# Node biases as a weight row, the encoder's weights loaded and centred by themselves, and VectorE's checks split, in the prologue of a graph network kernel

## The chip, the cores and the metric

The kernel runs on one core of a Trainium2 chip. The metric is the time of one execution on the device, in microseconds (us), as the median of several runs. The core has five engines with queues of their own: TensorE (PE in the rows, PEld for its weight loads), VectorE (DVE), ScalarE (ACT), GpSimd (POOL) and SyncE (SP), which only issues transfers. They meet through semaphores.

## The reference, cut to what matters

A graph has 3,125 nodes with 16 features and 103,125 directed edges with 8 features. Nodes and edges are encoded to 64 features each; two rounds of message passing follow; a decoder and two SAGE convolutions end it.

```python
def _mlp(x, w0, b0, w1, b1):
    return jax.nn.silu(x @ w0 + b0) @ w1 + b1
n = _ln(_mlp(node_feat, node_enc_w0, ..., node_enc_b1), node_enc_g, node_enc_beta)
e = _ln(_mlp(edge_feat, edge_enc_w0, ..., edge_enc_b1), edge_enc_g, edge_enc_beta)
for s in range(S):                                   # S = 2
    ce = jnp.concatenate([e, n[senders], n[receivers]], axis=-1)
    e = e + _ln(_mlp(ce, edge_blk_w0[s], ...), ...)
    agg = jax.ops.segment_sum(e, receivers, num_segments=num_nodes)
    n = n + _ln(_mlp(jnp.concatenate([n, agg], axis=-1), node_blk_w0[s], ...), ...)
return _mlp(n, dec_w0, dec_b0, dec_w1, dec_b1)
```

`_ln` is a layer norm over the 64 features. Around this stand `x = _layernorm(x + gnn(x))` and `x = _layernorm(x + sage(x))`, where a SAGE convolution takes the mean over a node's edges.

## The kernel before

Edges are cut into 101 chunks of 1,024 (8 tiles of 128), nodes into 25 tiles in 7 blocks (`TILES_OF`: 4, 4, 4, 4, 4, 2, 3). There are four stages in time.

**Prologue.** Weights arrive in one packed array (`packed`, 128 x 1,977 words, one transfer on SP's queue). The second weight matrix of every MLP, and its bias row, are centred by VectorE (the mean over the 64 output features is taken off: `centre_weights`), so that the layer norm needs no mean. The nodes are encoded in four batches (`BATCHES`: blocks 0 and 1, 2 and 3, 4 and 5, 6). For each block, TensorE makes the first product (`first_product`, L958), ScalarE the silu (`hidden`, L734), TensorE the second product, whose bias comes from a product of a row of ones with the bias row (L966) ahead of one product per tile (L968), ScalarE the squares (`squares`, L741), VectorE the variance and the inverse root (`encode`, L1519 and L1500 to L1505) and the scaled rows z (L1526); then TensorE turns z back (`turn_back`, L977), ScalarE adds gain and offset (`nodes`, L748), TensorE multiplies by the sender and receiver weights (`tables`, L986), and ScalarE moves the result to SBUF (L754). SP writes each batch to `send_tab` in device memory (L476). TensorE's order over the stages is fixed by hand: group g holds the tables of batch g-3, the turns of g-2, the second products of g-1, the first products of g. Between its parts of the encoder, VectorE checks the graph (that receivers are sorted and close together): `find_bases`, `relative_rows`, `keep_bases`, `find_spans`, `find_runs`, `find_gaps`, and `decide` writes a flag; `edge_weights` spreads the centred edge weights. In the run here the flag takes the `Else` branch of every engine.

**Pass 0 and pass 1.** Both go over all chunks. For each tile, GpSimd issues one indirect DMA that gathers 128 rows of the senders' table (`gather_deep`, L660): 8 per chunk, into a ring of four chunks. TensorE turns the gathered rows (L1135), adds the receivers' part (L1144) and the edges' (L1156), and makes the second product (L1102). GpSimd waits only for the table to be stored, and for TensorE to have used the chunk four back. While chunks run, the nodes of finished blocks go through their own MLP, spread over the chunks (`node_step`, seven blocks a pass): its bias product is L1038, its second product L1041. Pass 1 gathers from `send_tab[1]`, which needs the node steps of pass 0.

**Tail.** The last block's node steps of pass 1, then both SAGE convolutions as products with stored pair counts (`weigh`, L1266), a last layer norm, and the output.

Of the kernel before, what the change touches and what calls it, by code (L numbers as in the profile page):

```python
# [8 lines left out]
D = 64  # L9
# [3 lines left out]
P = 128  # L13
# [51 lines left out]
PIECES = ([(f"w1_{s}", P, D) for s in range(3)] + [(f"nw1_{s}", D, D) for s in range(3)] +  # L65
          [(f"b1_{s}", 1, D) for s in range(3)] + [(f"nb1_{s}", 1, D) for s in range(3)] +
          [(f"w_a{s}", P, D) for s in range(2)] + [("enc_w0", 2 * D_EDGE, P)] +
          [(f"w_e{s}", P, P) for s in range(2)] + [(f"w_sr{s}", D, 2 * D) for s in range(2)] +
          [(f"w_n{s}", D + 1, D) for s in range(2)] + [("nenc_w0", D_NODE, D), ("dec_w0", D, D), ("dec_w1", D, D_NODE)] +
# [4 lines left out]
          [(f"{n}{s}", D, 1) for n in ("nb0_", "ngam", "nbet") for s in range(3)] +  # L74
          [("dec_b0", D, 1), ("s_b1", D_SAGE, 1), ("win_row", WROWS, 1), ("late_row", P, TILES_OF[-1])])
PACKED = sum(c for _, _, c in PIECES)


def build(nc, I, out):
# [4 lines left out]
    with ctx:  # L84
# [57 lines left out]
        centred = packed[:, 0:12 * D].rearrange("p (m d) -> p m d", d=D)  # L142
        w_a_both = packed[:, 12 * D:14 * D].rearrange("p (s d) -> p s d", d=D)
# [14 lines left out]
        row_mean = sb("row_mean", [P, 12])  # L158
# [45 lines left out]
        def part(words, dt=f32, rows=P):  # L204
# [56 lines left out]
                   for w in (words[:, 4 * HALF:4 * HALF + GROUP * HPAIRS // 2], pair_words)]  # L261
# [18 lines left out]
        st = sems("st", "packed_in x_in rows_in later_in consts ident chain rel_ready biases biasrow_in mm prepared "  # L280
                        "flag_ready sent pool_set ready rows_out src_in")
        CENTRED, DIAG, SPANS, FOLDED = 1, 2, 3, 4
# [168 lines left out]
        def _(sp):  # L451
            sp.dma_start(packed[:, :], I["packed"]).then_inc(st["packed_in"], 16)
            sp.dma_start(dst_rows_i[:, :], I["dst_rows"]).then_inc(st["rows_in"], 16)
            sp.dma_start(dst_em_i, I["dst_em"]).then_inc(st["later_in"], 16)
# [12 lines left out]
            sp.wait_ge(st["biases"], 1)  # L467
            sp.dma_start(bias_dram.rearrange("(a s) t d -> a s t d", a=1), b1_part[:, :, :, :]).then_inc(st["sent"], 16)
            sp.wait_ge(st["sent"], 16)
            for t in range(TILES):  # L470
                sp.dma_start(b1_rows_all[:, :, t, :], bias_dram.rearrange("s a d -> a s d")).then_inc(st["biasrow_in"], 16)
            sp.wait_ge(st["rel_ready"], 1)
# [248 lines left out]
        def _(act):  # L721
# [3 lines left out]
            act.wait_ge(st["packed_in"], 16)  # L725
            act.wait_ge(st["consts"], 1)

# [204 lines left out]
            encode()  # L932
            act.wait_ge(st["flag_ready"], 1)
# [15 lines left out]
        def _(pe):  # L949
# [3 lines left out]
            def encode():  # L953
# [7 lines left out]
                def second_product(b):  # L961
# [18 lines left out]
                def tables(b):  # L980
                    n = TILES_OF[b]
                    pe.wait_ge(nb["n"], b + 1)
# [7 lines left out]
                pe.wait_ge(st["packed_in"], 16)  # L990
# [29 lines left out]
            def node_step(p, g, b, j):  # L1020
# [15 lines left out]
                if j == 1:  # L1036
                    pe.wait_ge(nb["h"], i + 1)
                    mm(ps_node[:, 0:n * D], ones[0:1, :], bc(centred[0:1, 10 + p:11 + p, :], [1, n, D]),  # L1038
                       start=True, stop=False)
                    for t in range(n):  # L1040
                        last = mm(ps_node[:, t * D:(t + 1) * D], hn2[0][0:D, t * P:(t + 1) * P], nw1[1 + p][:, :],  # L1041
                                  start=False, stop=t == n - 1)
                    last.then_inc(nb["y"], 1)
# [296 lines left out]
            pe.wait_ge(st["biasrow_in"], 16 * TILES)  # L1340
# [20 lines left out]
        def _(dve):  # L1361
# [10 lines left out]
            for t in sq_buf:  # L1372
                v.memset(t[:, :, D:D + 1], EPS)
            for t in sqn2:
# [6 lines left out]

# [703 lines left out]
```

## Time and profile before

| | us |
|---|---|
| median of three runs | 2277.84 |
| lowest and highest of the three | 2272.98, 2283.78 |
| the profiled execution, its own time | 2277.09 |
| its span (first to last instruction) | 2275.3 |
| busy PE, PEld | 1961.0, 1233.3 |
| busy DVE, POOL, ACT | 1565.1, 1559.2, 701.5 |

The shares are means over stages with different limits, so what a change is worth has to be read where it stands. Times in the rows further down count from the start of the span.

### The profile page before, as it was taken

The page shows a single profiled execution, that of the slowest core. Times are in us where ns is not written, and L with a number is a line of the kernel's source. Part 1 is how long each engine was busy: PE and PEld are TensorE (multiplying, and loading weights), DVE is VectorE, ACT ScalarE, POOL GpSimd, SP SyncE. Part 2 cuts the span into 40 slices and gives each one's busy share as a digit, 9 for nine tenths or more (in the row PEclk, how much of TensorE's full clock was granted, in tenths as well). Part 3 has the DMA queues.
Part 4 walks back from the last instruction along what each step waited for, and adds up shares of the span by engine and source line. Part 5 has one row for each costly group of instructions (what it writes and reads, how often), then busy time and mean ns, then how long its engine had stood idle before and what let it go on. Part 6 is the DMA issues. An engine that isn't in the chain of part 4 may idle for free. (4 is left out here: it accounts for less than half of the span.)

```text
span 2275.3 us, 45196 instructions
## 1 busy us (share of the span) xinstructions
PE 1961.0 (86%) x13510; PEld 1233.3 (54%) x13510; DVE 1565.1 (69%) x6142; ACT 701.5 (31%) x1231; POOL 1559.2 (69%) x1623
## 2 busy tenths in 40 slices
PE   8699999999899999899687787887888888798696
PEld 5365566666566566566344444544445544444366
DVE  5576666767667677667698778777678777777532
ACT  2233333333333333333133333332233232333210
POOL 1677777777777777777677777777777777777100
PEclk9999998999999999999798788797788787888687
DMA  2333333333333333332344433343334344333455
GB/s 70 85 90 86 82 85 82 85 91 87 79 92 84 81 93 84 81 90 79 95 135 109 108 101 102 105 105 101 100 97 112 100 103 102 102 89 82 172 220 218
DMA packets 192478, 231.34 MB, mean 102 GB/s; under 512 B 101886, under 2 KB 113279, under 8 KB 190803
## 3 DMA queue, kind: packets, MB, share of 16 engines
q1 hardware_dynamic: 134114, 173.03, 22.6%
q0 software_dynamic: 51584, 52.93, 13.0%
q10 hardware_dynamic: 6528, 2.41, 0.5%
q8 instruction: 113, 1.85, 0.3%
q14 instruction: 139, 1.13, 0.1%
HBM read 174.99 MB, written 53.23 MB: 100 GB/s over the span
## 5 line engine op out<-in xcount | busy, mean ns | idle before, releaser
L660 POOL DMA_INDIRECT arena<-send_tab,src_all x796 | 764.7, 961 | 305.1 <-issue 246.7
L660 POOL DMA_INDIRECT more_slots<-send_tab,src_all x784 | 753.2, 961 | 239.1 <-issue 238.8
L853 ACT ACTIVATE arena<-ps_pre,packed 128x512 f32<-128x512 f32 x303 | 208.3, 687 | 846.0 <-PE ps_pre L1156 509.7
L1177 PEld LDWEIGHTS ps_seg<-arena 128*64 128x64 f32 x4848 | 290.6, 148 | 186.3 <-issue 177.6
L1700 DVE TENSOR_REDUCE var_buf<-arena 128x8 f32<-128x520 f32 x303 | 209.0, 691 | 261.8 <-ACT arena L858 261.7
L1102 PE MATMUL ps_y<-w_bd,arena 128*128 128x128 f32 x2424 | 387.7, 308 | 0.0
L1102 PEld LDWEIGHTS ps_y<-w_bd,arena 128*128 128x128 f32 x2424 | 326.0, 209 | 77.1 <-issue 77.1
L1177 PE MATMUL ps_seg<-arena 128*64 128x38 f32 x4848 | 327.0, 239 | 4.5 <-DVE agg L1731 4.5
L858 ACT ACTIVATE arena<-ps_y 128x512 f32<-128x512 f32 x303 | 180.9, 597 | 418.7 <-PE ps_y L1102 408.7
L1654 DVE TENSOR_SCALAR arena<-arena 128x500 bf16<-128x500 f16 x808 | 283.3, 355 | 34.7 <-PE ps_zt L1084 17.3
L1156 PE MATMUL ps_pre<-arena,packed 128*128 128x512 f32 x404 | 266.1, 745 | 3.0 <-ACT arena L864 3.0
L1705 DVE TENSOR_TENSOR arena<-ps_y,rstd_buf 128x512 f32<-128x512 f32 x303 | 200.1, 687 | 7.0
L1731 DVE TENSOR_TENSOR agg<-agg,ps_seg 128x76 f32 (+1 forms) x404 | 85.0, 210 | 125.7 <-PE ps_seg L1177 65.4
L1135 PE MATMUL ps_pre<-ident,more_slots 128*128 128x128 f32 x400 | 69.5, 301 | 103.0 <-DMA more_slots<-send_tab,src_all 102.7
L1135 PE MATMUL ps_pre<-ident,arena 128*128 128x128 f32 x408 | 70.7, 301 | 95.4 <-DMA arena<-send_tab,src_all 95.3
L1099 PE MATMUL ps_y<-b_rows,ones_bf 3*128 3x512 bf16 x303 | 125.2, 413 | 31.3 <-DVE arena L1705 23.4
L1643 DVE TENSOR_SCALAR arena<-arena 128x128 bf16<-128x128 f16 x808 | 144.7, 273 | 0.0
L1712 DVE SCALAR_TENSOR_TENSOR arena<-ps_zt,packed,arena 128x512 f32<-128x512 f32 x101 | 75.7, 750 | 90.6 <-PE ps_zt L1110 90.4
L1093 PE MATMUL ps_pre<-arena,packed 16*128 16x512 f32 x202 | 116.0, 654 | 5.1 <-DMA arena<-in_attr_fm 5.1
L1505 DVE SCALAR_TENSOR_TENSOR rstd_buf<-newton_t,rstd_buf 128x8 f32<-128x8 f32 (+2 forms) x636 | 106.8, 168 | 14.9
L1110 PE MATMUL ps_zt<-ident,arena 128*128 128x128 f32 x808 | 112.8, 283 | 2.9 <-DVE arena L1705 2.9
L1504 DVE SCALAR_TENSOR_TENSOR newton_t<-newton_t,var_buf 128x8 f32<-128x8 f32 (+2 forms) x636 | 105.9, 167 | 11.6
(229 smaller groups left out, 2276.9 us busy)
## 6 DMA issues: line engine op xcount, KB each, us to landing
arena<-rel_dram SPq DMA_DIRECT2D x202, 228.0 KB
arena<-pairs_dram SPq DMA_DIRECT2D x10, 3087.5 KB, 16.2
e_dram<-arena SPq DMA_DIRECT2D x101, 256.0 KB
arena<-e_dram SPq DMA_DIRECT2D x101, 256.0 KB
pairs_dram<-arena SPq DMA_DIRECT2D x88, 237.5 KB
arena<-send_tab,src_all POOLq DMA_INDIRECT x796
more_slots<-send_tab,src_all POOLq DMA_INDIRECT x784
prw_ring<-recv_parts SPq DMA_DIRECT2D x404, 14.2 KB
```

The costliest lines, as they stand in the source:

```text
L660: nc.gpsimd.indirect_dma_start(out=g_deep[rows_slot(p, c)][:, t, :], out_offset=None, in_=rows_tab, in_offset=bass.IndirectOffsetOnAxis(ap ...
L853: nc.scalar.activation(h_buf[i], ps_pre[i][:, :], ACT.Silu, bias=bias).then_inc(h, 1)
L858: nc.scalar.activation(sq_buf[i][:, :, 0:D], y_bank(i)[:, :].rearrange("p (t d) -> p t d", d=D), ACT.Square, scale=D ** -0.5).then_inc(sq, 1)
L1099: mm(y_bank(i)[:, :], ones_bf[0:PARTS, :], b1_rows[w][:, :, :].rearrange("a t d -> a (t d)"), start=True, stop=False)
L1102: last = mm(y_bank(i)[:, j * P:(j + 1) * P], h_buf[i][:, j * P:(j + 1) * P], w1_bd[w][:, :], start=False, stop=j == J - 1)
L1135: last = mm(ps_pre[1][:, j * P:(j + 1) * P], rows_of[:, 2 * j:2 * j + 2, :].rearrange("p t d -> p (t d)"), ident[:, :], is_transpose=n == ...
L1156: mm(ps_pre[1][:, :], w_e[p][:, :], e, start=False, stop=True).then_inc(s["blk_pre"], 1)
L1177: last = mm(ps_seg[at:at + rows, 2 * hf * WCOLS:(2 * hf + 1) * WCOLS], z, ohe_ring[u][:, t, :], start=j == 0, stop=j == J - 1)
L1643: last = v.tensor_scalar(lo_oh[q][:, t, :], pair_iota[:, 0:P], lo_em[:, c * TILES + t:c * TILES + t + 1], None, ALU.is_equal)
L1654: ins = v.tensor_scalar(pair_oh[g][:, i, :], pair_iota, key_em[:, key:key + 1], None, ALU.is_equal)
L1700: v.tensor_reduce(out=var_buf[:, i * TILES:(i + 1) * TILES], in_=sq_buf[i][:, :, :], axis=AX.X, op=ALU.add).then_inc(done, 1)
L1705: v.tensor_tensor(z[:, :, :], y_bank(i)[:, :].rearrange("p (t d) -> p t d", d=D), bc(rstd_buf[:, i * TILES:(i + 1) * TILES].unsqueeze(2), ...
```

## The change

Four things are changed.

1. The node MLPs' second weight matrix gets its bias as row 64 (`under`), and the hidden activations `hn2` get a row of ones there, set once. The second product takes 65 rows in place of 64, and the bias products of the encoder (7) and of the node steps (14) go.
2. What the node encoder needs first (`HEAD`: 131 of the columns) is a transfer of its own, ahead of `dst_rows`; the rest follows behind `dst_rows`. TensorE and ScalarE begin on the head; the tables wait for the rest. VectorE centres the head's matrix by itself (`centre_head`, 65 x 64) and the other eight pieces later, ahead of `edge_weights`.
3. ScalarE makes one silu of a single element before it waits, which brings its table load with it.
4. VectorE's `find_spans` is cut in two: its second half, `find_rises`, comes after `encode(1)`.

Semaphores are merged (`prepared` counts the relative rows and the biases too, `bias_moved` both steps of the biases), with no other wait added.

```diff
+HEAD = [("nenc_w0", D_NODE, D), ("nb0_0", D, 1), ("ngam0", D, 1), ("nbet0", D, 1), ("nw1_0", D + 1, D)]
+PIECES = (HEAD + [(f"w1_{s}", P, D) for s in range(3)] + [(f"nw1_{s}", D + 1, D) for s in range(1, 3)] +
...
-            sp.dma_start(packed[:, :], I["packed"]).then_inc(st["packed_in"], 16)
+            sp.dma_start(packed[:, 0:HEAD_COLS], I["packed"][:, 0:HEAD_COLS]).then_inc(st["head_in"], 16)
             sp.dma_start(dst_rows_i[:, :], I["dst_rows"]).then_inc(st["rows_in"], 16)
+            sp.dma_start(packed[:, HEAD_COLS:], I["packed"][:, HEAD_COLS:]).then_inc(st["packed_in"], 16)
...
-            act.wait_ge(st["packed_in"], 16)
             act.wait_ge(st["consts"], 1)
+            nc.scalar.activation(first_silu[:, :], zero[0:1, :], ACT.Silu, bias=zero[0:1, :])
+            act.wait_ge(st["head_in"], 16)
...
-                    mm(y[:, 0:n * D], ones[0:1, :], bc(centred[0:1, 9:10, :], [1, n, D]), start=True, stop=False)
                     for j in range(n):
-                        last = mm(y[:, j * D:(j + 1) * D], hn2[b % 2][0:D, j * P:(j + 1) * P], nw1[0][:, :],
-                                  start=False, stop=j == n - 1)
+                        last = mm(y[:, j * D:(j + 1) * D], hn2[b % 2][0:D + 1, j * P:(j + 1) * P], nw1[0][:, :],
+                                  start=True, stop=True)
...
-                    mm(ps_node[:, 0:n * D], ones[0:1, :], bc(centred[0:1, 10 + p:11 + p, :], [1, n, D]),
-                       start=True, stop=False)
...
+            for t in hn2:
+                v.memset(t[D:D + 1, :], 1.0)
...
+            def centre_head():
+                w = nw1[0][:, :]
+                dve.wait_ge(st["head_in"], 16)
+                link(v.tensor_reduce(out=head_mean[:, :], in_=w, axis=AX.X, op=ALU.add))
+                link(v.tensor_scalar(head_mean[:, :], head_mean[:, :], 1.0 / D, None, ALU.mult))
+                link(v.tensor_scalar(w, w, head_mean[:, :], None, ALU.subtract))
+                v.nop().then_inc(st["prepared"], 1)
...
-            centre_weights()
+            centre_head()
             find_bases()
             encode(0)
             relative_rows()
             keep_bases()
             find_spans()
             encode(1)
+            find_rises()
             find_runs()
             find_gaps()
+            centre_weights()
             edge_weights()
             encode(2)
```

TensorE's first rows in the prologue, before (first products of blocks 0 and 1, then bias and second products; L1006 spreads the bases for the checks):

```order
L958 MATMUL ps_pre<-arena,packed 64x512 x2
L966 MATMUL ps_y<-packed,ones 128x256
L968 MATMUL ps_y<-packed,hn 128x64 x4
L966 MATMUL ps_y<-packed,ones 128x256
L968 MATMUL ps_y<-packed,hn 128x64 x4
L1006 MATMUL ps_node<-arena,ones 128x224
```

The same place of the changed kernel:

```order
L965 MATMUL ps_pre<-arena,packed 64x512 x2
L974 MATMUL ps_y<-packed,hn 128x64 x8
L1013 MATMUL ps_node<-arena,ones 128x224
L965 MATMUL ps_pre<-arena,packed 64x512 x2
L983 MATMUL ps_zt<-ident,zn 64x128 x4
```

The two bias products are gone, and the eight second products stand directly behind the first ones; the rest keeps its order.

VectorE between the scaled rows of batch 1 (L1526) and the variances of batch 2 (L1519), before (`rises` and `span_f` belong to the checks, `w_bd` and `b_part` to the edge weights):

```order
L1411 TENSOR_SCALAR span_f<-span_f 112x1
L1413 TENSOR_TENSOR arena<-arena 112x1023
L1414 TENSOR_REDUCE span_f<-arena 112x1
L1415 TENSOR_SCALAR span_f<-span_f 112x1
L1519 TENSOR_REDUCE var_buf<-sqn 128x4 x2
...
L1526 TENSOR_TENSOR zn<-ps_y,rstd_buf 128x256 x2
L1418 TENSOR_TENSOR arena<-arena 112x896
L1420 TENSOR_REDUCE span_f<-arena 112x1
...
L1460 COPY w_bd<-packed 64x3x64 x2
```

The same place of the changed kernel:

```order
L1425 TENSOR_SCALAR span_f<-span_f 112x1
L1535 TENSOR_REDUCE var_buf<-sqn 128x4 x2
...
L1542 TENSOR_TENSOR zn<-ps_y,rstd_buf 128x256 x2
L1429 TENSOR_TENSOR arena<-arena 112x1023
L1430 TENSOR_REDUCE span_f<-arena 112x1
L1431 TENSOR_SCALAR span_f<-span_f 112x1
L1434 TENSOR_TENSOR arena<-arena 112x896
...
L1399 TENSOR_REDUCE row_mean<-packed 128x8
L1400 TENSOR_SCALAR row_mean<-row_mean 128x8
L1401 TENSOR_TENSOR packed<-packed,row_mean 128x512
L1476 COPY w_bd<-packed 64x3x64 x2
```

Three rows of the checks have moved from ahead of batch 1's variances to behind its scaled rows, and three rows of centring from the head of the program to ahead of the edge weights; all of them now stand ahead of batch 2's variances.

## Rows read from the trace of the kernel before

**Rows 1.** Line L660, the gathers: durations, idle before them, who waited.
```profile
L660 POOL DMA_INDIRECT arena<-send_tab,src_all x796: 941/947/1392, 65.2 to 2112.9; - x199
...
  DMA send_tab<-agg: 57.2, 1
...
  PE ps_pre L1135: 198.0, 117
```

**Rows 2.** Busy time by stretch, PE, PEld, DVE, ACT, POOL; then clock, DMA.
```profile
865.00:1065.00 200.00, 186.90 (x1539) 124.21 (x1539) 135.02 (x426) 66.73 (x106) 151.55 (x159) 0.97 0.31 85
...
1465.00:1865.00 400.00, 334.12 (x1754) 190.14 (x1753) 299.98 (x1382) 127.00 (x213) 303.65 (x317) 0.81 0.40 103
```

**Rows 3.** Timeline, GpSimd's first gather: start, us, engine, line [idle before].
```profile
65.18 1.39 POOL L660 DMA_INDIRECT arena<-send_tab,src_all  x1 [57.19 <-DMA send_tab<-agg]
```

**Rows 4.** Timeline of the prologue, TensorE and ScalarE up to batch 1.
```profile
8.68 3.64 PE L958 MATMUL ps_pre<-arena,packed 16*64 16x512 f32 x4 [8.68 <-DMA packed<-in_packed]
...
10.71 1.28 ACT L734 ACT_TABLE_LOAD   x1 [10.71 <-PE ps_pre L958]
...
19.00 0.38 ACT L741 ACTIVATE sqn<-ps_y 128x256 f32<-128x256 f32 x1 [2.66 <-PE ps_y L968]
...
25.38 1.22 PE L966 MATMUL ps_y<-packed,ones 1*128 1x256 f32 x2
...
26.53 1.97 PE L968 MATMUL ps_y<-packed,hn 64*128 64x64 f32 x8
```

**Rows 5.** Timeline of the prologue, VectorE.
```profile
8.69 0.95 DVE L1384 TENSOR_REDUCE row_mean<-packed 128x12 f32<-128x768 f32 x1 [7.03 <-DMA packed<-in_packed]
...
28.70 1.21 DVE L1413 TENSOR_TENSOR arena<-arena 112x1023 f32<-112x1023 int32 x1
...
31.39 0.42 DVE L1519 TENSOR_REDUCE var_buf<-sqn 128x4 f32<-128x260 f32 x1
...
34.66 0.76 DVE L1526 TENSOR_TENSOR zn<-ps_y,rstd_buf 128x256 f32<-128x256 f32 x2
...
41.29 0.34 DVE L1466 CAST b_part<-b_rest 1x192 bf16<-1x192 f32 x1
...
45.41 0.29 DVE L1519 TENSOR_REDUCE var_buf<-sqn 128x2 f32<-128x130 f32 x1 [1.23 <-ACT sqn L741]
```

**Rows 6.** Timeline of the prologue, TensorE turns block 4 back.
```profile
48.93 1.06 PE L977 MATMUL ps_zt<-ident,zn 128*64 128x128 f32 x4
```

**Rows 7.** Timeline between the passes: block 6's variance, the first gather behind it.
```profile
1116.63 0.36 DVE L1560 TENSOR_REDUCE var_buf<-sqn 128x3 f32<-128x195 f32 x1
...
1131.89 0.98 POOL L660 DMA_INDIRECT arena<-send_tab,src_all  x1 [5.70 <-issue]
```

**Rows 8.** Timeline of the tail: block 6's products, then the first pair product.
```profile
2141.48 1.00 PE L1038 MATMUL ps_node<-packed,ones 1*128 1x192 f32 x2 [0.73 <-ACT hn L780]
...
2142.41 1.54 PE L1041 MATMUL ps_node<-packed,hn 64*128 64x64 f32 x6
...
2159.48 10.43 PE L1266 MATMUL ps_zt<-arena,row_parts 128*48 128x266 bf16 x150 [0.48 <-DVE row_parts L1543]
```

**Rows 9.** Transfers issued in the first 15 us: KB, us from issue to landing.
```profile
packed<-in_packed SPq DMA_DIRECT2D x1, 988.5 KB, 7.8
extra<-in_dst_rows SPq DMA_DIRECT2D x1, 448.0 KB, 10.3
...
arena<-in_x_fm ACTq DMA_DIRECT2D x1, 200.0 KB, 5.5
```

**Rows 10.** Lines L1032 and L1034: products over 65 and over 64 rows.
```profile
L1032 PE MATMUL ps_node<-n_fm,packed x28: 379/643/1116, 289.8 to 2137.0; 65*64 65x512 f32 x20, 65*64 65x256 f32 x4, 65*64 65x384 f32 x4
...
L1034 PE MATMUL ps_node<-agg,w_ag x14: 376/640/1112, 1324.4 to 2138.4; 64*64 64x512 f32 x10, 64*64 64x256 f32 x2, 64*64 64x384 f32 x2
```

**Rows 11.** Busy time in a stretch of the prologue, columns as in rows 2.
```profile
14.00:56.00 42.00, 42.00 (x137) 27.80 (x137) 25.16 (x95) 12.41 (x22) 0.00 (x0) 1.00 0.08 19
```

**Rows 12.** Timeline of pass 0: the second products of a node step.
```profile
301.38 1.10 PE L1041 MATMUL ps_node<-packed,hn 64*128 64x64 f32 x8
```

More of the change, by code:

```diff
@@ L73 @@
           [(f"{n}{s}", P, 1) for n in ("b0_", "gam", "bet") for s in range(3)] + [("gam_stack", P, 1)] +
-          [(f"{n}{s}", D, 1) for n in ("nb0_", "ngam", "nbet") for s in range(3)] +
+          [(f"{n}{s}", D, 1) for n in ("nb0_", "ngam", "nbet") for s in range(1, 3)] +
           [("dec_b0", D, 1), ("s_b1", D_SAGE, 1), ("win_row", WROWS, 1), ("late_row", P, TILES_OF[-1])])
 PACKED = sum(c for _, _, c in PIECES)
+HEAD_COLS = sum(c for _, _, c in HEAD)
 def build(nc, I, out):
@@ L277, in build @@
         ps_node = bank("ps_node")
-        st = sems("st", "packed_in x_in rows_in later_in consts ident chain rel_ready biases biasrow_in mm prepared "
-                        "flag_ready sent pool_set ready rows_out src_in")
-        CENTRED, DIAG, SPANS, FOLDED = 1, 2, 3, 4
+        st = sems("st", "packed_in x_in rows_in later_in consts ident chain bias_moved head_in mm prepared "
+                        "flag_ready pool_set ready rows_out src_in")
+        CENTRED, DIAG, RELATIVE, SPANS, BIASES, FOLDED = 1, 2, 3, 4, 5, 6
         BASES, SPANS_TURNED, BETAS = 1, 2, 3
@@ L932, in _ @@
             encode()
+            act.wait_ge(st["packed_in"], 16)
             act.wait_ge(st["flag_ready"], 1)
@@ L1037, in node_step @@
                     pe.wait_ge(nb["h"], i + 1)
[L1038 to L1039 removed]
                     for t in range(n):
[L1041 to L1042 removed]
+                        last = mm(ps_node[:, t * D:(t + 1) * D], hn2[0][0:D + 1, t * P:(t + 1) * P], nw1[1 + p][:, :],
+                                  start=True, stop=True)
                     last.then_inc(nb["y"], 1)
@@ L1400, in relative_rows @@
                     last = v.tensor_scalar(rel_rows[:, h, :], dst_rows[:, h, :], base_f[:, h:h + 1], None, ALU.subtract)
-                last.then_inc(st["rel_ready"], 1)
+                last.then_inc(st["prepared"], 1)
             def find_spans():
@@ L1466, in edge_weights @@
                 link(v.tensor_copy(b1_part[:, :, 2, :], b1_rest[:, :, :]))
-                v.nop().then_inc(st["biases"], 1)
+                v.nop().then_inc(st["prepared"], 1)
             def fold_weights():
@@ L2001, in twice, with under @@
         return np.concatenate([m, m])
+    def under(m, row):
+        return np.concatenate([m, row.reshape(1, -1)])
     def diagonal(m):
@@ L2011, in sides @@
         return np.concatenate([rows, np.zeros((D - PROWS, m.shape[1]), m.dtype), rows])
-    piece = {"enc_w0": diagonal(w["edge_enc_w0"]), "w1_0": twice(w["edge_enc_w1"]), "nw1_0": w["node_enc_w1"],
-             "b1_0": w["edge_enc_b1"], "nb1_0": w["node_enc_b1"], "b0_0": twice(w["edge_enc_b0"]),
+    piece = {"enc_w0": diagonal(w["edge_enc_w0"]), "w1_0": twice(w["edge_enc_w1"]), "nw1_0": under(w["node_enc_w1"], w["node_enc_b1"]),
+             "b1_0": w["edge_enc_b1"], "b0_0": twice(w["edge_enc_b0"]),
              "gam0": twice(w["edge_enc_g"]), "bet0": twice(w["edge_enc_beta"]), "nb0_0": w["node_enc_b0"],
```

36 lines of the change are left out of this document (19 added, 17 removed).

## The prediction

> **What bounds the kernel now.** I read the shares first, and they mislead: PE has the largest (86%), yet it is not what sets the time. The view of line L660, who waited and for what, shows why. GpSimd begins its first gather at 65.2 us and its last at 2112.9, and 1,612 gathers lie between [rows 1]: 2047.7 / 1611 = 1.27 us each, with 0.95 of it busy and the rest the fixed gap between two issues. Its one long wait is the 57.2 us ahead of the first gather, for the table; TensorE in turn waited 198.0 us for gathered rows [rows 1]. Busy time by stretch says the same: in 865 to 1065 us GpSimd is busy 151.6 of 200 us, a gather each 1.26 us, with TensorE at 186.9, and in 1465 to 1865 us the pace is 1.26 again while TensorE's clock is 0.81 and VectorE and TensorE both have room [rows 2]. So the program is a prologue up to the first gather at 65.18 [rows 3], a stream of gathers that nothing hurries, and a tail. What the change takes off the prologue or the tail counts in full; what it takes off TensorE inside the passes only lengthens TensorE's wait.
>
> The prologue is read next, in order of time: TensorE's and ScalarE's rows up to batch 1 [rows 4], VectorE's [rows 5], then where batch 2 is turned back [rows 6]. The reader is to see which engine is last at each hand-over.
>
> **The change, part by part.** All terms are shifts of an event to an earlier time.
>
> The start. TensorE's first product waits at 8.68 for the packed weights [rows 4], which land 7.8 us after their issue; `x_fm`, issued at the same time, lands after 5.5 [rows 9]. The head has 67 KB, so `x_fm` is last, and the first product can begin 7.8 - 5.5 = 2.3 us earlier, at 6.4. Bounds: nothing, if `x_fm` or the head takes as long as the whole array did, and 4.7, if `x_fm` takes half its time now that 921 KB stand behind `dst_rows`. I take 2.3, because something else of the same queue (`dst_rows`, 448 KB) moves into the place of the bytes that go. The Trainium skill, page "DMA: Bandwidth & Descriptors", section "Issuing engines are not separate DMA queues", says that transfers of all issuers run on the same 16 engines and interleave; by that rule `x_fm` still shares its engines. The sum needs only the row's 5.5.
>
> Batch 0. The first products take 3.64 us, and at 10.71 the table load of 1.28 stands between them and the first silu; the squares of block 1 begin at 19.00, 10.3 us after the start [rows 4]. Without table load and bias products: 3.64, then eight and eight second products at 1.97 each (the same form [rows 4]), with 0.1 to the squares, 7.7 us, since the two silus end behind the first products. The load runs while the head is in flight. Start at 6.4, squares at 14.05: the shift is 5.0. VectorE's part must be there: `dst_rows` landed 10.3 us after issue behind 988 KB [rows 9], now behind 67, and the checks before TensorE's L1006 need some 2.5 us of VectorE, so it may land as late as 11.5, where it landed before.
>
> Batch 1. Two more bias products go, each 26.53 - 25.38 = 1.15 us [rows 4]: 5.0 + 2.3 = 7.3. VectorE would have been in the way, so the split counts here: L1413 to L1415 stood from 28.70 to 31.39 ahead of the variances [rows 5]. Without them VectorE is free at 28.7 - 5.0 = 23.7, ahead of block 3's squares at 24.3. The scaled rows of batch 1, over at 35.4 [rows 5], end at 28.1.
>
> Batch 2: here the change gives back. VectorE now owes, ahead of batch 2's variances: the moved checks, 2.7 us; the runs, gaps and edge weights, from 35.4 to 41.63, 6.2 us; and the centring of eight pieces. For twelve the reduction took 0.95 [rows 5]; two thirds of that twice (I take the subtraction at the reduction's price), and 0.2 for the means between them, are 1.5. 28.1 + 10.4 = 38.5. TensorE's squares for block 5 would be there at 36 by the same reckoning, so VectorE is last: variances, root and scaled rows take 0.45 and then, from 45.41 to TensorE's turn at 48.93, at most 3.5, of which 0.5 was TensorE's own work on the tables; 38.5 + 0.45 + 3.0 = 41.95, with 0.1 of signal 42.05. The turn stood at 48.93 [rows 6]: the shift is 6.9, and 1.7 us of what batch 1 had won is gone, as idle time of TensorE.
>
> Batch 3. From that turn everything goes as before but for one bias product over 192 columns. The same form took 2142.41 - 2141.48 = 0.93 in the tail [rows 8]. Shift 7.8. It goes through the last tables, their store and the first gather: 65.2 becomes 57.4. SP's queue is not in the way: the biases, which it waits for ahead of the tables, are ready 3 us earlier than before, and the last table is stored 13 us after them.
>
> Nothing after that takes it away: `ready`, the splits and the weights folded behind them all hang on the same last table.
>
> The passes. Fourteen bias products go. Thirteen lie where the gathers set the pace: nothing. The one at the end of pass 0 I looked at closely, since the gathers stand still for 5.7 us there, for the second table. But block 6's variance comes only at 1116.63 [rows 7], behind VectorE's own one-hots and keys, and the squares that it needs were there long before: nothing either. If that cover were gone, it would be the 0.93. The 14th is in the tail, with nothing beside it: bias product, second products, and so on to the first pair product at 2159.48, which waits for VectorE's row parts [rows 8]. That gives 0.93.
>
> 65 rows in place of 64. A product over 65 rows has a median of 643 ns and one over 64 rows 640 [rows 10]: nothing. The two rows of ones are set while the head is in flight: nothing, and were that cover gone, below 1 us.
>
> Sum: 7.8 + 0.9 = 8.7 us. The profiled execution took 2277.09, the median is 2277.84. So 2268.4 against its own time, and 2269.1 against the median, which I give as 2269.
>
> **The rivals.**
>
> *TensorE's clock rises in the prologue* (faster by 15). The second products take 1.97 us there and 1.10 in pass 0 [rows 4, 12], the same form: the prologue runs at the lower of the two levels, 1.2 GHz, although the clock column prints 1.00, and although TensorE is busy without a gap from 14 to 56 us [rows 11]. If denser work of more rows released it, two batches' second products and the turns on the path would shorten, by 0.87 for each eight products: two such in batch 1, and about as much again in turns and tables behind batches 2 and 3, 4.5 to 6.5 in all, 2264. Against it stands that 42 us without a gap did not do it. The Trainium skill, page "TensorE: Matmul & The Clock Gate", section "Part 1: The HAM clock gate", has sustained activity release the clock; by that rule the prologue should already run at 2.4 GHz, and the trace does not agree.
>
> *The bias products count in the passes* (faster by 14). If TensorE were the bound of pass 0, seven node steps without them would add 5 us: 2264. The waits for gathers in pass 0 and 1 speak against it [rows 1, 2].
>
> *The start does not move.* `x_fm`, or `dst_rows` and with it the checks, lands late. Then 2.3 to 3 us go: 2271.5. For it: the transfers are untested in this order.
>
> *The change doesn't do what it says*: the shorter prologue is eaten between the passes, where the gathers wait for a table whose chain runs through VectorE's and SP's order. It would have to lose all 7.8 at 1131.89 [rows 7]; this gives 2277. Against it: every wait of that chain hangs on work that shifts too.
>
> *Slower: pass 1 falls under TensorE's clock.* There TensorE is busy 334 of 400 us at a granted 0.81 [rows 2]; it becomes the bound when the clock is below 0.81 x 334 / 400 = 0.68. At 0.65 each of 101 chunks of 10 us would take 4% more, 40 us less the gain: about 2309; it turns slower than before from 0.67 on. Against it: fourteen products of over 9,000 don't change the load.
>
> **How the numbers follow.** Forecast 57%, the start that doesn't move 14%, eaten between the passes 8%, clock in the prologue 9%, bias products in the passes 6%, slower 3%; 3% for what I don't see. The forecast's own range is the shift between 6.5 and 10 us, by the bounds of the start and of VectorE's share in batch 2: 2267 to 2271. For eight in ten I reach from 2263 to 2276, which takes in both faster rivals and the late start, and the spread of three runs (2273 to 2284) around a median. 0.5% is 11.4 us, about what a measurement of this kernel can tell from no change, so faster by over 0.5% means below 2266.5: the two faster rivals, 15%, and a tenth of the forecast by an earlier `x_fm` or the spread: 24%. Slower by over 0.5%: 4%. Within: 72%.
>
> **What would show it.** Right: the first gather at 57.4 (56 to 59), the first product at 6.4, block 1's squares at 14, TensorE idle for 1 to 2 us ahead of the turn at 42; the stretch from first to last gather unchanged at 2047.7; from the last gather to the end 0.9 less. Wrong: a first gather below 55 (clock or transfers), a longer stretch between first and last gather (the passes take it back), second products at 1.1 us in the prologue.

## The result and the profile after

The changed kernel took 2262.76 us (median of 4 runs, 2260.04 to 2266.24) against 2278.20 of the kernel before: ratio 0.993, 95% interval 0.9912 to 0.9947. That is 15.4 us, where 8.7 were forecast, and 0.24 us below the lower end of the range. Three later measurements, each beside the kernel before on its own chip, gave 2267.48, 2267.73 and 2267.72 us, ratios 0.9946, 0.9949 and 0.9940; the mean of the four ratios is 0.9941, or 13.4 us. The first time was a low one, and the forecast is short all the same, by about 5 us by the mean of the four.

| | before | after |
|---|---|---|
| profiled execution, us | 2277.09 | 2266.24 |
| its span | 2275.3 | 2264.3 |
| first product | 8.68 | 5.82 |
| block 4 turned back | 48.93 | 40.61 |
| first gather | 65.18 | 55.56 |
| last gather | 2112.9 | 2100.0 |
| first gather to end of span | 2210.1 | 2208.7 |

So of 11.0 us between the two spans, 9.6 are an earlier first gather, and 1.4 lie behind it. The block 4 row is the turn of batch 2. First the timeline of the changed kernel's prologue, the rows that answer to [rows 3 to 6]: start, length, engine, line, operation, count, and in brackets the idle time before.

```profile
2.15 1.28 ACT L731 ACT_TABLE_LOAD   x1 [2.15 <-issue]
...
5.82 3.64 PE L965 MATMUL ps_pre<-arena,packed 16*64 16x512 f32 x4 [5.82 <-DMA packed<-in_packed]
...
9.39 3.67 PE L974 MATMUL ps_y<-packed,hn 65*128 65x64 f32 x16
...
13.11 0.38 ACT L747 ACTIVATE sqn<-ps_y 128x256 f32<-128x256 f32 x1 [1.32 <-PE ps_y L974]
...
17.45 1.06 PE L983 MATMUL ps_zt<-ident,zn 128*64 128x128 f32 x4
...
22.71 0.38 ACT L747 ACTIVATE sqn<-ps_y 128x256 f32<-128x256 f32 x1 [1.32 <-PE ps_y L974]
22.80 0.75 DVE L1535 TENSOR_REDUCE var_buf<-sqn 128x4 f32<-128x260 f32 x2
25.80 0.75 DVE L1542 TENSOR_TENSOR zn<-ps_y,rstd_buf 128x256 f32<-128x256 f32 x2
26.47 1.21 DVE L1429 TENSOR_TENSOR arena<-arena 112x1023 f32<-112x1023 int32 x1
27.36 1.06 PE L983 MATMUL ps_zt<-ident,zn 128*64 128x128 f32 x4
...
33.90 0.28 ACT L747 ACTIVATE sqn<-ps_y 128x128 f32<-128x128 f32 x1 [0.47 <-PE ps_y L974]
...
36.78 0.34 DVE L1482 CAST b_part<-b_rest 1x192 bf16<-1x192 f32 x1
37.26 0.62 DVE L1535 TENSOR_REDUCE var_buf<-sqn 128x4 f32<-128x260 f32 x2
...
40.61 1.06 PE L983 MATMUL ps_zt<-ident,zn 128*64 128x128 f32 x4 [2.81 <-DVE zn L1542]
...
45.81 0.36 DVE L1535 TENSOR_REDUCE var_buf<-sqn 128x3 f32<-128x195 f32 x1 [4.42 <-ACT sqn L747]
...
48.83 0.42 PE L983 MATMUL ps_zt<-ident,zn 128*64 128x128 f32 x1 [1.42 <-DVE zn L1542]
...
55.56 1.45 POOL L665 DMA_INDIRECT arena<-send_tab,src_all  x1 [47.57 <-DMA send_tab<-agg]
```

The order of hand-overs is the one forecast. The table load lies ahead of the data. In batch 1 the chain of products is last (squares at 22.71, variances at 22.80). In batch 2 VectorE is last: block 5's squares are there at 33.90, its variances begin at 37.26, and TensorE idles 2.81 us ahead of the turn at 40.61. In batch 3 VectorE idles 4.42 us instead.

The gathers, in the view of their line, which answers to [rows 1], and GpSimd's restart between the passes, which answers to [rows 7]:

```profile
L665 POOL DMA_INDIRECT arena<-send_tab,src_all x796: 940/945/1446, 55.6 to 2100.0; - x199
...
  DMA send_tab<-agg: 47.6, 1
...
  PE ps_pre L1140: 214.9, 134
```

```profile
1105.61 0.35 DVE L1576 TENSOR_REDUCE var_buf<-sqn 128x3 f32<-128x195 f32 x1
...
1120.78 1.17 POOL L665 DMA_INDIRECT arena<-send_tab,src_all  x1 [3.13 <-issue]
```

TensorE waits 214.9 us for gathered rows, 16.9 more than before [rows 1]: its shorter node steps became longer waits, as forecast. The stretch from first to last gather is 2044.4 us here and not 2047.7, and the restart stands 11.1 us earlier and not 9.6. But that stretch is no fixed length: in the four profiles of the changed kernel it is 2044.4, 2045.5, 2047.5 and 2049.8 us, and in a second profile of the kernel before 2049.3. These few microseconds can't be put down to the change.

The tail, which answers to [rows 8]:

```profile
2129.49 0.58 ACT L786 ACTIVATE hn<-ps_node,packed 64x384 f32<-64x384 f32 x1 [5.33 <-PE ps_node L1042]
...
2130.12 1.54 PE L1046 MATMUL ps_node<-packed,hn 65*128 65x64 f32 x6 [0.73 <-ACT hn L786]
...
2147.17 9.31 PE L1271 MATMUL ps_zt<-arena,row_parts 128*48 128x266 bf16 x150 [0.48 <-DVE row_parts L1559]
```

From the start of the second products to the first pair product it takes 17.05 us, before 17.07 [rows 8], and the 0.93 us of the bias product ahead of them are gone. But from the last gather to that pair product it takes 47.2 us, before 46.6, and behind the last gather the whole still takes 164.3 us, before 162.4: the forecast 0.9 us don't show there.

### The profile page after: what moved, and what is told of

Read it like the earlier page. It is cut to its first block and busy times, and to the rows that moved or that the text cites. A ratio compares the mean times of both kernels' runs of the same rounds, so it can differ in the third digit from the quotient of the medians.

```text
span 2264.3 us, 45119 instructions
## 1 busy us (share of the span) xinstructions
PE 1933.8 (85%) x13468; PEld 1220.4 (54%) x13468; DVE 1564.0 (69%) x6147; ACT 702.1 (31%) x1232; POOL 1558.8 (69%) x1623
## 5 line engine op out<-in xcount | busy, mean ns | idle before, releaser
L1161 PE MATMUL ps_pre<-arena,packed 128*128 128x512 f32 x404 | 261.5, 733 | 3.0 <-ACT arena L870 3.0
L1104 PE MATMUL ps_y<-b_rows,ones_bf 3*128 3x512 bf16 x303 | 125.0, 412 | 32.9 <-DVE arena L1721 26.5
L1140 PEld LDWEIGHTS ps_pre<-ident,arena 128*128 128x128 f32 x408 | 50.0, 154 | 124.9 <-issue 123.4
L1140 PEld LDWEIGHTS ps_pre<-ident,more_slots 128*128 128x128 f32 x400 | 47.9, 151 | 123.6 <-issue 122.7
```

The source lines that it names most:

```text
L1104: mm(y_bank(i)[:, :], ones_bf[0:PARTS, :], b1_rows[w][:, :, :].rearrange("a t d -> a (t d)"), start=True, stop=False)
L1140: last = mm(ps_pre[1][:, j * P:(j + 1) * P], rows_of[:, 2 * j:2 * j + 2, :].rearrange("p t d -> p (t d)"), ident[:, :], is_transpose=n == ...
L1161: mm(ps_pre[1][:, :], w_e[p][:, :], e, start=False, stop=True).then_inc(s["blk_pre"], 1)
```

## The experiments

Each run was timed beside the kernel before; all but the first, and the three repeats of the changed kernel, change the new kernel. Theory A is the prediction's: the first gather passes its shift on to the end, and of the node steps' bias products only the last one counts. Its rivals are named in the expectations.

**The kernel before against itself.** No edit.

> The kernel before against itself. Both theories: ratio 1.000. Its use is the width: the medians of before and after stand 15.4 us apart, the two profiled executions only 11.0 us apart. Theory A (the gather stream of GpSimd carries the time, the gain is the earlier first gather plus a microsecond at the end) needs the difference of 4 us to be spread between executions, so an interval of at least 3 us to either side here. Theory B (a few microseconds more come from elsewhere in the kernel and the profiled execution merely missed them) allows it to be narrower than that.

Ratio 1.0008, interval 0.9995 to 1.0021 (12 runs). Its executions lie between 2276.22 and 2284.59 us, and its profiled one was its fastest. The interval takes in 1, and a single profiled execution may stand 5 us off its median: a difference of two traces behind the first gather, such as the 1.4 us above, can't be read as an effect. From the first gather to the end of the span this second profile took 2209.5 us, where the four of the changed kernel took 2208.7, 2207.8, 2210.1 and 2211.6: what the change gains behind the first gather shows in the times alone, and no profile shows where it lies.

**The changed kernel again**, three times. No edit.

> The changed kernel once more, with more rounds. Theory A: 9.6 us of earlier first gather, 1.5 at the restart between the passes and 0 to 1 at the end, 10 to 12 us in all, ratio 0.9947 to 0.9956. Theory B: the first measurement, 15.4 us, holds: ratio 0.993.

> The changed kernel, third measurement, as the partner of the three below. So far 15.4 and 12.3 us below the kernel before. By the sum that the traces now give (9.8 us of first gather, 3.0 us between the first gather and the last, nothing in the tail): 12.8 us below, ratio 0.9944.

> The changed kernel, fourth measurement. If the first, 15.4 us below the kernel before, was a low one: 11 to 13 us below again. If the spread is even around 13.5: 13 to 15.

Ratios 0.9946 (0.9925 to 0.9966), 0.9949 (0.9929 to 0.9969) and 0.9940 (0.9923 to 0.9956). The mean with the first is 0.9941, the yardstick for the runs below; where a run was timed together with one of these, that partner is named too. The first gather came at 54.91, 55.41 and 55.38 us.

**Nine memsets ahead of the first gather.**

```
                     pool.wait_ge(st["src_in"], 16)
+                    if p == 0 and c == 0:
+                        for i in range(9):
+                            nc.gpsimd.memset(idle_buf[:, :], 0.0).then_inc(st["idled"], 1)
+                            pool.wait_ge(st["idled"], i + 1)
```

> The changed kernel with nine small memsets, some 9 us in all, on GpSimd between its wait for the stored tables and its first gather; nothing else differs. Theory A: the first gather comes at 64.5 us and the whole kernel is 9 us longer (8 to 10), so 1 to 3 us below the kernel before. A rival, theory S (the slots of the gather ring are filled ahead, so a later start is in part caught up by the end of pass 0): 3 to 7 us longer only. Theory B: 9 us longer, and still 5 us below the kernel before.

2275.30 us, ratio 0.9985 (0.9972 to 0.9998). GpSimd's timeline of that run:

```profile
55.11 9.12 POOL L667 MEMSET idle_buf<- 128x1024 f32 x9 [47.12 <-DMA send_tab<-agg]
64.51 1.10 POOL L670 DMA_INDIRECT arena<-send_tab,src_all  x1 [0.28 <-POOL idle_buf L667]
```

The first gather is 9.2 us later than in the changed kernel's four profiles (55.3 on average), the end 10.0 us later by the ratios (9.2 is inside the interval). From the first gather to the end of the span it took 2208.6 us, within the 2207.8 to 2211.6 of the changed kernel. Nothing is caught up: theory S falls, and a microsecond at the first gather is a microsecond at the end. With the first gather back at 64.5, 0.5 us from where the kernel before has it, 3.4 us of gain remain (0.5 to 6.4 by the interval), where theory A has 1.5; this run alone doesn't tell the two apart.

**The node steps' bias products back, once, three times and seven times.**

```
+                    mm(ps_node[:, 0:n * D], ones[D:D + 1, :], bc(nw1[1 + p][D:D + 1, :].unsqueeze(1), [1, n, D]),
+                       start=True, stop=False)
                     for t in range(n):
-                        last = mm(..., hn2[0][0:D + 1, ...], nw1[1 + p][:, :], start=True, stop=True)
+                        last = mm(..., hn2[0][0:D, ...], nw1[1 + p][0:D, :], start=False, stop=t == n - 1)
```

> The changed kernel with the 14 one-row bias products of the node steps back (out of the weight row and the row of ones, as a product by itself ahead of the four), everything of the prologue as changed. Theory A: only the last node step lies on the path, 0.9 us: 0.5 to 1.5 us above the changed kernel, and the stretch from first to last gather stays 2044 us. Theory B: the bias products hold TensorE up within the passes, so 4 to 5 us above the changed kernel. First gather at 55.6 us in both.

> The changed kernel with three one-row bias products in each of the 14 node steps (the first two are overwritten by the third), so three times the dose of the run with one. That run stood 2.5 us above the changed kernel, with intervals of 3 to 4 us, and its last node step 5 us later. Theory A (only the very last node step is on the path, 0.9 us a dose): 2.8 us above the changed kernel. Theory C (the products cost their time at the turn between the passes too, and push TensorE's last chunks further behind the last gather): 2.5 us a dose, 7 to 8 us above the changed kernel, and the first product of the last node step 30 us or more behind the last gather, where it is 24.9 without them.

> The changed kernel with seven one-row bias products in each of the 14 node steps (all but the last overwritten). Theory A (0.9 us a dose, only the last node step): 6.5 us above the changed kernel. Theory C (the dose also counts at the turn between the passes and once more in the tail, 2 to 2.5 us each): 14 to 17 us above it.

| doses in each of 14 node steps | ratio to before | 95% interval | above the changed kernel, us |
|---|---|---|---|
| 1 | 0.9955 | 0.9940 to 0.9971 | 3.2 (2.1 to its partner) |
| 3 | 0.9963 | 0.9950 to 0.9977 | 5.0 |
| 7 | 0.9991 | 0.9978 to 1.0004 | 11.4 (11.6 to its partner) |

Seven doses cost 11.4 us, 1.6 each if they cost alike, with 0.3 to 0.5 to either side (by the scatter of the executions, and by the intervals of the ratios). Theory A's 0.93 lies outside both, the 2 at the lower end of theory C outside the narrower one only. One dose by itself is not clear of theory A: its interval is 3 to 4 us to either side. The first gather stood at 55.3 to 55.5 in all three, so the cost lies behind it. Where? Busy time by stretch of pass 0 and of pass 1: first the changed kernel, then seven doses, each PE, PEld, DVE, ACT, POOL, then clock and DMA.

```profile
60.00:1060.00 1000.00, 918.15 (x7530) 608.88 (x7529) 668.67 (x2092) 337.86 (x535) 758.54 (x793) 0.98 0.32 85
1140.00:2090.00 950.00, 783.05 (x4230) 450.32 (x4229) 723.39 (x3365) 301.53 (x507) 721.14 (x752) 0.82 0.39 103
```

```profile
60.00:1060.00 1000.00, 948.47 (x7535) 633.49 (x7535) 665.72 (x2069) 334.70 (x530) 758.50 (x793) 0.95 0.33 85
1140.00:2090.00 950.00, 792.51 (x4322) 457.52 (x4321) 728.15 (x3376) 300.83 (x507) 721.53 (x750) 0.84 0.42 103
```

In pass 0 TensorE is busy 92% of the time, with seven doses 95%, and the granted clock is 0.98 against 0.95. What became of that room shows at the turn between the passes, where GpSimd waits until TensorE has used up the last gathered chunks; here its first gather of pass 1, in the changed kernel and with seven doses:

```profile
1076.27 0.94 POOL L665 DMA_INDIRECT arena<-early_tab,src_all  x1 [3.20 <-PE ps_pre L1149]
```

```profile
1084.37 0.94 POOL L665 DMA_INDIRECT arena<-early_tab,src_all  x1 [10.87 <-PE ps_pre L1154]
```

In no profile does a gather inside a pass wait for more than the 0.3 us that lie between any two issues; the queue stands still only here and at the restart. The four profiles of the changed kernel wait 3.15 to 4.30 us here, the two of the kernel before 3.22 and 3.12, one dose 3.10, three doses 3.21, seven 10.87. So TensorE's waits inside pass 0 hide one dose and three, and with seven it falls behind the gathers: 6.6 to 7.7 of the 11.4 us are this wait. By the whole of pass 0, from the first gather to the first one of pass 1, seven doses took 1028.9 us; the changed kernel took 1020.7, 1021.7, 1022.5 and 1024.8, and the kernel before, with its one dose, 1020.4 and 1023.5. From there to the last gather seven doses took 1024.8, the changed kernel 1023.7 to 1025.1. From the last gather to the first pair product one, three and seven doses took 51.4, 49.2 and 51.8 us, the changed kernel 47.0 to 47.7, but the kernel before with its one dose 46.6 and 45.8. A small dose thus has no place that the profiles agree on. The time of a pass follows other things too: a kernel with no dose (v2, second run) took 1027.2 for pass 0, with a wait of 5.5 at the turn.

**Only the node steps changed:** the encoder's bias products back, one transfer, no early table load.

> The changed kernel with the encoder's bias products back, one transfer and no early table load: of the change only the node steps, and a packed array that is 192 columns narrower, are left. First product at 7.6 us and first gather 56.5 us behind it, at 64.1, 0.9 us earlier than before. Theory A: 1.8 us below the kernel before (0.9 and 0.9). Theory C: 3 to 3.5 us below (0.9 and 2 to 2.5).

2274.70 us, ratio 0.9974 (0.9961 to 0.9986), so 5.9 us below the kernel before (3.2 to 8.9). The first product came at 7.45 and the first gather at 64.49, 0.7 us earlier than before. 5.2 us remain for 14 bias products; theory A's 0.9 lies outside even the interval's end of 2.5, and theory C's 2 to 2.5 just reach it. This kernel's profile shows 2208.3 us from first gather to end, the two of the kernel before 2210.1 and 2209.5. And its stretch from first product to first gather is 57.04 us, not the 56.5 expected: VectorE's new order, with the centring behind batch 1, stayed in, and costs 0.5 to 0.6 us: block 5's squares are there at 43.88, its variances begin at 44.90.

**The encoder's bias products back.**

```
+                    mm(y[:, 0:n * D], ones[D:D + 1, :], bc(nw1[0][D:D + 1, :].unsqueeze(1), [1, n, D]), start=True, stop=False)
                     for j in range(n):
-                        last = mm(..., hn2[b % 2][0:D + 1, ...], nw1[0][:, :], start=True, stop=True)
+                        last = mm(..., hn2[b % 2][0:D, ...], nw1[0][0:D, :], start=False, stop=j == n - 1)
```

> The changed kernel with the seven one-row bias products of the node encoder back, the rest as changed. In the two traces the squares of block 1 moved 3.0 us more than the start, and the normalised rows of batch 1 another 3.0. Theory A (these products are on the chain of batches 0 and 1, and VectorE's long stretch of 10.7 us starts at the end of it): first gather 6 us later, at 61.5 us, total 6 us above the changed kernel. A rival (VectorE's stretch of checks and weights covers part of it, since batch 2's squares wait 3.3 us for it today): first gather 3 us later.

```profile
5.43 3.64 PE L965 MATMUL ps_pre<-arena,packed 16*64 16x512 f32 x4 [5.43 <-DMA packed<-in_packed]
...
19.73 1.06 PE L984 MATMUL ps_zt<-ident,zn 128*64 128x128 f32 x4
...
32.41 1.06 PE L984 MATMUL ps_zt<-ident,zn 128*64 128x128 f32 x4
...
45.68 1.06 PE L984 MATMUL ps_zt<-ident,zn 128*64 128x128 f32 x4 [0.48 <-DVE zn L1543]
...
55.13 0.85 PE L984 MATMUL ps_zt<-ident,zn 128*64 128x128 f32 x3 [1.60 <-DVE zn L1543]
...
61.92 1.40 POOL L665 DMA_INDIRECT arena<-send_tab,src_all  x1 [53.93 <-DMA send_tab<-agg]
```

From first product to first gather this is 61.92 - 5.43 = 56.49 us. The changed kernel takes 49.74 or 49.75 in each of its four profiles, the kernel before 56.50 and 56.45. This distance repeats to 0.05 us, and the seven bias products are worth 6.75 us of it, 0.96 each on the average. They don't cost alike: measured from the first product, the turns of the four batches come 2.7, 5.4, 5.5 and 6.7 us later than in the changed kernel, so the two products of batch 0 cost 2.7, those of batch 1 2.8, those of batch 2, where VectorE is last, nothing, and the one of batch 3 1.2. That the 6.75 is also the whole difference to the kernel before is because two other parts cancel: the early table load gives about 0.6, and the centring moved behind batch 1 takes about as much. The rival, 3 us, falls. The ratio is 0.9963 (0.9950 to 0.9975), 5.0 us above the changed kernel.

**One transfer for all weights.**

```
-            sp.dma_start(packed[:, 0:HEAD_COLS], I["packed"][:, 0:HEAD_COLS]).then_inc(st["head_in"], 16)
+            sp.dma_start(packed[:, :], I["packed"]).then_inc(st["packed_in"], 16)
```

> The changed kernel with the packed weights in one transfer again, so the first product waits for all of them; the order of work and the sums stay as changed. Theory A: first product at 8.7 us instead of 5.8, first gather 2.9 us later, total 2.9 us above the changed kernel. A rival (the other inputs, which share the queues with the small transfer, come sooner in exchange): 1 us or less.

```profile
7.57 3.64 PE L964 MATMUL ps_pre<-arena,packed 16*64 16x512 f32 x4 [7.57 <-DMA packed<-in_packed]
...
57.33 1.45 POOL L664 DMA_INDIRECT arena<-send_tab,src_all  x1 [49.35 <-DMA send_tab<-agg]
```

The first product moves by 2.0 us only (5.57 on average with two transfers). The single array is narrower than before, 892.5 KB and not 988.5, since three bias pieces are rows of others now, and the first product came at 7.57 and 7.45 with it, where it came at 8.68 and 8.43 before; so about 1.0 of the 3.0 us of the start goes with the narrower array, by two profiles with it in one transfer and two of the kernel before. From first product to first gather 49.76 us, unchanged. Ratio 0.9948 (0.9927 to 0.9968), 1.6 us above the changed kernel.

**VectorE's check of the rises back ahead of batch 1; no early table load.** One line moved, one line taken out.

> The changed kernel with the check of the rises ahead of the encoder's batch 1 again, where the kernel before had it. The variances of batch 1 wait 0.1 us for the squares today, so about 2 us of checks put the turn of block 2 at 29 to 29.5 us. Theory A (VectorE's stretch between batches 1 and 2 bounds, and it becomes shorter by the same work): turn of block 4 and first gather unchanged within 0.5 us, total unchanged. A rival (the chain of batch 2's products starts later too): first gather 2 us later, total 2 us above the changed kernel.

> The changed kernel without the one-element Silu that makes ScalarE load its function table ahead of the data. The load (1.28 us) then falls behind the first product, where the first hidden values wait for it. Theory A: everything from there on 1.3 us later, first gather at 56.6 to 57 us, total 1.3 us above the changed kernel. A rival (the load is hidden behind the wait for the first product anyway): no change of the first gather.

Both ratios are 0.9949, the same as that of the changed kernel timed together with them. With the rises back the distance from first product to first gather is 49.78 us: the turn of block 2 came 1.6 us later (28.38) and the turn of block 4 at the same distance from the start, so splitting the checks gave nothing. Without the early load it is 50.32, 0.57 longer: the other 0.7 of the load's 1.28 us fall while TensorE is still at its first products. Both of my numbers there, none and 1.3, were bounds of the answer.

**A new version:** gaps and centring behind batch 2, edge weights behind batch 3, the biases' round trip behind the tables.

```
             find_runs()
-            find_gaps()
-            centre_weights()
-            edge_weights()
             encode(2)
+            find_gaps()
             decide()
+            centre_weights()
             encode(3)
+            edge_weights()
```

> A new version: VectorE does the check of the gaps and the centring of the other weights behind the encoder's batch 2, and the edge weights behind batch 3, and SyncE moves the biases' round trip behind the stores of the tables. In the trace of the changed kernel the turn of block 4 waits 2.8 us for VectorE and the squares of block 5 lie 3.3 us before VectorE takes them; in the next batch VectorE idles 4.4 us. Theory A (whatever makes the first gather earlier makes the end earlier by as much): turn of block 4 at 37.8 us, first gather at 52.8 us, total 2.8 us below the changed kernel. Rivals: the late biases hold up the first chunks (no gain, and a wait of TensorE ahead of its first product of the passes), or the moved work only shifts the wait to batch 3 (gain under 1 us).

> The version with gaps, centring and edge weights behind batches 2 and 3 once more. Its first measurement stood 19 us below the kernel before, with the first gather at 52.2 us. If an earlier first gather makes the end earlier by as much: 3.0 us below the changed kernel of this same call, 15 to 17 us below the kernel before. A rival (the first measurement was chance): level with the changed kernel.

```profile
5.28 3.64 PE L965 MATMUL ps_pre<-arena,packed 16*64 16x512 f32 x4 [5.28 <-DMA packed<-in_packed]
...
37.18 1.06 PE L983 MATMUL ps_zt<-ident,zn 128*64 128x128 f32 x4
...
52.20 1.13 POOL L665 DMA_INDIRECT arena<-send_tab,src_all  x1 [44.21 <-DMA send_tab<-agg]
```

In the prologue it does what it should: TensorE's wait ahead of block 4's turn is gone, and from first product to first gather it takes 46.92 and 46.91 us, 2.8 less. The times are 2262.90 and 2268.84, ratios 0.9922 (0.9900 to 0.9944) and 0.9945 (0.9923 to 0.9966). The mean, 0.9934, is 1.7 us below the changed kernel's, and the second, beside its partner's 0.9949, 0.9. That fits 2.8 and fits nothing too: it is not slower, and not shown to be faster than the changed kernel.

## Why the prediction was wrong

**Structure: right.** The first gather decides, one to one (the memsets). VectorE is late in batch 2, and some of batch 1's gain is given back. The tables don't wait for SP.

**The start: 2.3 forecast, 3.0 found.** The product waits for the head, which landed 5.0 us after its issue, `x_fm` 4.8 after its own:

```profile
arena<-in_x_fm ACTq DMA_DIRECT2D x1, 200.0 KB, 4.8
...
packed<-in_packed SPq DMA_DIRECT2D x1, 65.5 KB, 5.0
```

`x_fm` took 5.5 before [rows 9]. The step that failed is "`x_fm` is last, and takes as long as before": it sped up a little, and the small head was last. What sped it up is open: with all 892.5 KB of weights in one transfer beside it `x_fm` took 4.7 us too.

**The encoder's bias products: 5.5 forecast for all that lies between first product and first gather, 6.75 found.** Batches 0 and 1 were priced too low. Block 1's squares followed the start by 7.29 us, where I had 7.65, and block 3's those of block 1 by 9.60 (I had 10.3). The products over 65 rows ran 16 in 3.67 us, 0.23 each, where eight took 1.97, 0.25 each, before [rows 4]; and a bias product of these batches was worth 1.3 to 1.4 us on the path, where I had its own 1.15. So the scaled rows of batch 1 began 8.9 us earlier (34.66 to 25.80), and not 7.3. In batch 2 the turn came 8.3 us earlier (48.93 to 40.61), so 0.5 was given back. The prediction says 1.7, but its own sum, from 7.3 to 6.9, has 0.4, and this step held: VectorE took 10.8 us from its scaled rows (begun at 25.80, so over by 26.5) to its next variances at 37.26, near the 10.4 that I had, and the turn followed those by 3.35 and not by 3.55. Batch 3's bias product gave 1.3 (8.3 to 9.6), not 0.9.

**"Thirteen lie where the gathers set the pace: nothing": wrong, as far as the times show.** Together with the tail's 0.93 I had 0.9 us for the node steps. Measured: 1.6 us for a dose by seven doses, 2.1 to 3.2 by one, 2.9 left when the memsets undo the prologue's gain (3.4 less 0.5 of first gather), 5.2 by the kernel with only this part. The last two compare with the kernel before and the first two with the changed kernel. No single value lies in all four intervals (1.1 to 2.1 by seven doses, 2.5 or more by the last); the doses need not cost alike. Something from 1.6 to 3 us is the fair reading, and only the runs with seven doses and with this part alone are clear of 0.9. The seven doses show how such a cost can come about: TensorE, busy 186.9 of 200 us in pass 0 [rows 2], falls behind, and GpSimd waits for it at the turn. That a single dose costs anything there is not shown (3.10 us of wait with it, 3.15 to 4.30 without), and the 0.93 of the tail is not seen either: from the last gather to the first pair product it took 47.0 to 47.7 us without the product, 46.6 and 45.8 in the kernel before. Where the time of the 14 products lies stays open. The rival that named this, bias products counting in the passes, stood at 6%, and 5 us of it was too much.

**The whole.** 9.7 us of first gather and 1.6 to 3 behind it are 11 to 13; four measurements give 13.4. Of the 4.7 us that the forecast lacks, 1.9 lie in the prologue, read from the traces; the other 2.8 lie behind the first gather. The rest, and what set the first time 5 us below the next three, stays open: the four profiles of the changed kernel span 2262.7 to 2267.0 with a first gather that moves by 0.65 only.

**The other rivals.** The second products ran at 421 ns in the median in the prologue, and down to 222 ns in the passes, so the clock of the prologue did not rise. By the rule of the Trainium skill, page "TensorE: Matmul & The Clock Gate", section "Part 1: The HAM clock gate", sustained activity should release it; this trace does not agree, now as before. The late start, the loss between the passes and the slower case did not happen: the restart's gap was 3.1 us and not longer than the 5.7 of before [rows 7]. I can't say what shortens it: it was 5.4 and 5.7 where the first gather stands at 65 and the prologue is as before, 5.7 in the kernel with only the node steps changed, 2.3 behind the memsets with the first gather at 64.5, and 3.9 with the encoder's bias products back and the first gather at 61.9. So it does not follow the bias products.

## What to carry to other kernels

A distance between two events of the prologue (here first product to first gather) repeats to 0.05 us, while whole runs scatter by 10: put the parts of a small change on such distances, and delay the event by hand once to learn what it is worth at the end. An engine that waits for another and is busy 92% of a pass has some room, but not much: one and three added products in each node step left the turn between the passes where it was, seven put 7 us there. Price what is taken off such an engine by several doses, and look where its lag comes out, not only at the name of the wait. Before work is spread over more places to clear a path, ask which engine is last at the next hand-over: here the split of the checks moved a wait and gave nothing.

## What the runs showed of the hardware

**What a one-row product costs.** On the encoder's path the seven cost 0.96 us each on the average, 1.3 to 1.4 in batches 0 and 1 and nothing in batch 2. In the node steps 98 of them (seven in each of 14) cost 11.4 us, 0.12 each: most of their time fits into waits, and not all of it. TensorE waited 208.1 to 224.3 us for gathered rows in the four profiles of the changed kernel, and 164.5 us with them.

**The granted clock follows the doses.** The mean granted clock over a kernel's timed executions was 0.888 for the kernel before (31 runs on one chip, 23 and 14 on others), 0.891 to 0.894 for the changed one, 0.894 with only the node steps changed, 0.887 with one dose back, 0.886 with three and 0.881 with seven; all kernels without a dose have 0.890 to 0.895. In nine of the fifteen later runs the executions with the higher clock are the faster ones, by 3.5 to 11 us for 0.01; in five they differ by less than 3 or not at all (the seven doses and the memsets among them), and with one transfer it is the other way round. So some of the time that the node steps' bias products cost may be clock; that was seen beside the times and not tested.

**A small VectorE operation beside a GpSimd memset.** VectorE's subtraction over 65x64 took 1.77 us in the changed kernel and 0.25 with one transfer. The rows, with GpSimd's memsets of the sums, which lie at the same place in both:

```profile
2.32 5.67 POOL L640 MEMSET agg<- 128x3328 f32 x2
6.27 1.77 DVE L1394 TENSOR_SCALAR packed<-packed,head_mean 65x64 f32<-65x64 f32 x1
```

```profile
2.32 5.67 POOL L639 MEMSET agg<- 128x3328 f32 x2
8.01 0.25 DVE L1393 TENSOR_SCALAR packed<-packed,head_mean 65x64 f32<-65x64 f32 x1
```

The rest of the weights (827 KB) was still landing beside the slow one, and that looks like the cause. The traces speak against it: they were issued at 1.66 and landed 9.2 us later, at 10.9, long after the operation was over. What fits is the memset, which ends at 7.99. In all 13 profiles with a separate head the subtraction starts anywhere from 5.60 to 6.27 and ends at 8.03 to 8.04. VectorE's small operations just before it (0.22 and 0.15 us) were not held up. No run moved the memset, so this is an agreement of times and not a test. It cost nothing here, since the second products begin at 9.39 behind the silu.
